# State space stage: the states of a chunk carried by another engine, two more drive products on GpSimd, side work placed anew

## The diff under test

- The copy of the last states is taken out of VectorE and given to ScalarE, which copies the pair that ended with unit Q-2 between the two halves of the decays of an odd unit Q.
- In each chunk the drive products of (tile 1, group 3) and (tile 5, group 1) move from VectorE to GpSimd: 14 instead of 16 on VectorE, 18 instead of 16 on GpSimd.
- `delta` starts 8 bytes later in its allocation.
- The tables that place side work are new: among others the RMS scale on ScalarE goes from unit 19 to 18, the RMS product on VectorE from 19 to 20, the outputs, convolutions, steps and gates by up to two units.

```diff
--- before.py
+++ after.py
@@ -1187,7 +1187,8 @@
     PHASE = 2
     DP = DT // 2
     MP = KT
-    ON_DVE = [gr % 2 == 1 for t in range(DT) for gr in range(GROUPS)]
+    TO_POOL = ((1, 3), (5, 1),)
+    ON_DVE = [gr % 2 == 1 and (t, gr) not in TO_POOL for t in range(DT) for gr in range(GROUPS)]
     DVE_GROUPS = 2
 
     def dve_inputs(n):
@@ -1224,7 +1225,7 @@
         rwide = sb("ssm_rwide", [P, ST, ROWS])
         normed = sb("ssm_normed", [ROWS, SW])
         bc = sb("ssm_bc", [P, 2 * 2 * GROUPS * SW + PHASE])[:, PHASE:].rearrange("p (b s g t) -> p b s g t", b=2, s=2, g=GROUPS)
-        delta = sb("ssm_delta", [P, DT, SW])
+        delta = sb("ssm_delta", [P, DT * SW + PHASE])[:, PHASE:].rearrange("p (t s) -> p t s", t=DT)
         du = sb("ssm_du", [P, 2, SW])
         rep = sb("ssm_rep", [P, 2, 2, J, SW])
         scan = sb("ssm_scan", [P, RING, J, SW])
@@ -1256,21 +1257,21 @@
 
 
         AT = {0: [("proj", 0), ("proj", 1)],
-              3: [("conv", 0)],
+              2: [("conv", 0)],
               4: [("proj", 2)],
-              6: [("conv", 1)],
-              7: [("proj", 3)],
-              9: [("conv", 2)],
-              10: [("conv", 3), ("out", 0)],
-              12: [("out", 1)],
+              5: [("conv", 1)],
+              7: [("conv", 2), ("proj", 3)],
+              10: [("conv", 3)],
+              12: [("out", 0)],
+              13: [("out", 1)],
               14: [("rows", 0)],
               17: [("square", 0), ("out", 2)],
               18: [("rms", 0)],
-              19: [("out", 3), ("gate", 0)],
-              20: [("step", 0)],
-              22: [("step", 1), ("gate", 1)],
-              23: [("step", 2)],
-              26: [("gate", 2)],
+              19: [("out", 3)],
+              20: [("step", 0), ("gate", 0)],
+              22: [("step", 1)],
+              24: [("gate", 1)],
+              26: [("step", 2), ("gate", 2)],
               28: [("step", 3), ("gate", 3)]}
         AHEAD = {"proj": 1, "conv": 1, "gate": 1, "rows": 1, "square": 1, "rms": 1, "step": 1, "out": -1}
         FIRST = (("proj", 0, 0), ("proj", 0, 1), ("conv", 0, 0), ("proj", 0, 2), ("conv", 0, 1), ("proj", 0, 3), ("conv", 0, 2), ("conv", 0, 3),
@@ -1299,13 +1300,13 @@
         def halves(kind, c, i):
             return bank(kind, c, i).rearrange("p (i t) -> p i t", i=2)
 
-        U_COPY, CONV_OUT, GATE_OUT = {2: 0, 3: 1, 6: 2, 10: 3}, {6: 0, 8: 1, 11: 2, 13: 3}, {23: 0, 27: 1, 28: 2, 30: 3}
-        SILU, ROWS_OUT, RMS, GATE_SILU, H_OUT = 15, 17, 19, 31, 12
+        U_COPY, CONV_OUT, GATE_OUT = {2: 0, 3: 1, 7: 2, 10: 3}, {5: 0, 7: 1, 10: 2, 12: 3}, {24: 0, 26: 1, 28: 2, 30: 3}
+        SILU, ROWS_OUT, RMS, GATE_SILU, H_OUT = 15, 17, 18, 31, 13
         LATE_GATE, LATE_STEP, LATE_SILU, LATE_DELTA = {2: 2, 4: 3}, {3: 2, 5: 3}, 5, {3: 2, 5: 3}
-        STEP_OUT = {23: 0, 24: 1, 27: 2, 29: 3}
-        NORMED = 19
-        DELTA = {23: 0, 24: 1, 27: 2, 30: 3}
-        OUT_COPY = {14: 0, 18: 1, 19: 2, 21: 3}
+        STEP_OUT = {23: 0, 25: 1, 27: 2, 29: 3}
+        NORMED = 20
+        DELTA = {23: 0, 25: 1, 27: 2, 30: 3}
+        OUT_COPY = {14: 0, 17: 1, 19: 2, 21: 3}
         GATE_Y, DRIVE, LAG = 3, 1, 2
 
         def drive(Q):
@@ -1712,6 +1713,13 @@
                     act.wait_ge(dve_input, dve_inputs(c * UNITS))
                 nc.scalar.copy(ps_b, bc[:, c % 2, 0, 1::2, :]).then_inc(b_set, 1)
 
+            def carry(Q):
+
+                t, gr = Q % UNITS // GROUPS, Q % GROUPS
+                pair = slice((Q - 1) % RING, Q % RING + 1)
+                act.wait_ge(scan_done, (Q + 1) * J)
+                nc.scalar.copy(state[:, t, gr - 1:gr + 1, :].unsqueeze(3), scan[:, pair, :, SW - 1:]).then_inc(carry_done, 1)
+
             def decays(c, q):
                 t, gr = q // GROUPS, q % GROUPS
                 Q, s = c * UNITS + q, c * DT + t
@@ -1725,6 +1733,8 @@
                         j = 2 * half + i
                         nc.scalar.activation(ps_decay[n % HALF_BANKS][:, i], rep[:, s % 2, 0, j, :], ACT.Exp,
                                              scale=amat[:, t, gr, j:j + 1]).then_inc(decay_done, 1)
+                    if half == 0 and Q % 2 and Q >= 3:
+                        carry(Q - 2)
 
             act.wait_ge(zeroed, 2)
             act.dma_start(win[:, :, DI:], d["win"].rearrange("(k p) m -> p k m", p=P)[:, :, DI:]).then_inc(g.win_in[1], 16)
@@ -1823,10 +1833,6 @@
                         dve.wait_ge(decay_done, Q * J + j + 2)
                     nc.vector.tensor_tensor_scan(drive(Q)[:, j, :], ps_decay[(2 * Q + j // 2) % HALF_BANKS][:, j % 2], drive(Q)[:, j, :],
                                                  state[:, t, gr, j:j + 1], ALU.mult, ALU.add).then_inc(scan_done, 1)
-                if gr % 2:
-                    dve.wait_ge(scan_done, (Q + 1) * J)
-                    pair = slice((Q - 1) % RING, Q % RING + 1)
-                    nc.vector.tensor_reduce(state[:, t, gr - 1:gr + 1, :], scan[:, pair, :, SW - 1:], AX.X, ALU.max).then_inc(carry_done, 1)
 
             def gate_y(s):
 
```

## The computation

```python
proj = hidden_states @ W_in.T
u, gate = split(proj, 2)
u = silu(depthwise_conv(u, conv_w, taps=4) + conv_b)
dt, Bm, Cm = split(u @ Wx.T, [32, 48])        # each then RMS-normed
delta = softplus(dt @ Wdt.T + dt_bias)
def step(state, (d_t, B_t, C_t, u_t)):
    dA = exp(d_t[..., None] * A)
    state = dA * state + (d_t * u_t)[..., None] * B_t[:, None, :]
    y_t = einsum('bdn,bn->bd', state, C_t)
    return state, y_t
y = (ys + u * D_param) * silu(gate)
return y @ W_out.T
```

## The kernel as it stood

| what | value |
|---|---|
| median of 3 runs | 1886.45 us (1873.71 to 1889.04) |
| profiled execution, its own time | 1893.53 us |
| its span | 1891.7 us |
| granted TensorE clock, mean | 0.856 |
| busy over the span | PE 83%, DVE 72%, ACT 58%, GpSimd (POOL) 49% |
| scans (L1824) | first at 859.5 us, last at 1763.2 us: 8 chunks of about 113 us |

### One profiled run, no edit

One profiled execution on the slowest core, in us unless ns is written; L12 is line 12 of the kernel. 1 busy time (PEld: TensorE's weight loads), 2 busy tenths in 40 slices (PEclk: granted clock), 3 DMA queues, 4 the chain that ended last, 5 costly groups with the idle time before them and its releaser, 6 DMA issues. The chain is left out here.

```text
span 1891.7 us, 24451 instructions
## 1 busy us (share of the span) xinstructions
PE 1578.7 (83%) x8168; PEld 864.5 (46%) x8168; DVE 1367.6 (72%) x2228; ACT 1100.9 (58%) x2090; POOL 921.0 (49%) x598
## 2 busy tenths in 40 slices
PE   6888999999959997588688898888988888755668
PEld 2531232322227443466365565565665656422432
DVE  3248888888336311407999999999999999999323
ACT  2323666666832010537787777778777776855128
POOL 0000000001006301346989898988989889899303
PEclk9865999999975599589799898898989999966679
DMA  6311000000048344925355554545455454554112
GB/s 232 152 52 65 3 3 3 3 3 3 3 125 304 124 132 156 323 72 117 88 118 120 118 127 103 132 103 123 112 129 118 101 127 98 124 117 106 43 69 90
DMA packets 152989, 195.79 MB, mean 103 GB/s; under 512 B 17907, under 2 KB 123139, under 8 KB 151198
## 3 DMA queue, kind: packets, MB, share of 16 engines
q1 hardware_dynamic: 143692, 167.19, 34.1%
q0 software_dynamic: 4608, 16.80, 2.4%
q10 hardware_dynamic: 4564, 10.24, 1.4%
HBM read 141.81 MB, written 52.37 MB: 103 GB/s over the span
## 5 line engine op out<-in xcount | busy, mean ns | idle before, releaser
L1824 DVE TENSOR_TENSOR_SCAN ssm_scan<-ssm_psum,ssm_state,ssm_scan 128x256 f32<-128x256 f32 x1024 | 676.7, 728 | 13.6 <-ACT ssm_psum L1726 13.6
L1455 POOL TENSOR_TENSOR ssm_scan<-ssm_scan,ssm_bc 128x1024 f32<-128x1024 f32 x256 | 510.9, 1997 | 94.3 <-DVE ssm_scan L1824 92.9
L1726 ACT ACTIVATE ssm_psum<-ssm_rep,ssm_a 128x256 f32<-128x256 f32 x1024 | 438.7, 468 | 195.7 <-DVE ssm_scan L1824 192.0
L641 ACT ACTIVATE att_probs<-att_psum 128x1024 f32<-128x1024 f32 x256 | 248.6, 1021 | 111.8 <-PE att_psum L577 111.6
L678 DVE TENSOR_REDUCE att_rowmax<-att_psum 128x1 f32<-128x512 f32 x448 | 278.4, 682 | 44.9 <-PE att_psum L559 44.5
L1432 POOL TENSOR_TENSOR ssm_scan<-ssm_rep,ssm_bc 128x1024 f32<-128x1024 f32 x128 | 255.5, 1996 | 22.8 <-PE ssm_psum L1558 13.4
L1558 PE MATMUL ssm_psum<-ssm_scan,ssm_select 128*32 128x256 f32 x2048 | 164.2, 422 | 93.6 <-POOL ssm_scan L1455 93.6
L530 POOL COPY att_v<-v_tokens 128x128 f32<-128x128 f32 x8 | 2.3, 291 | 335.4 <-ACT att_out L635 335.4
L559 PE MATMUL att_psum<-att_k,att_q 72*128 72x512 bf16 x448 | 162.0, 402 | 3.7 <-DVE att_rowmax L678 2.2
L1809 DVE TENSOR_TENSOR ssm_scan<-ssm_rep,ssm_psum 128x1024 f32<-128x1024 f32 x128 | 156.2, 1221 | 2.0 <-DMA ssm_rep<-drive_rows 1.4
L1536 PE MATMUL ssm_psum<-ssm_h,late_weights 128*128 128x256 f32 x512 | 136.9, 428 | 20.1 <-DVE ssm_delta L1798 15.8
(11 more groups left out here) (232 smaller groups left out, 1874.0 us busy)
## 6 DMA issues: line engine op xcount, KB each, us to landing
ssm_rep<-drive_rows SPq DMA_DIRECT2D x256, 256.0 KB, 4.8
qkv_wmod<-in_wmod SPq DMA_DIRECT2D x8, 1536.0 KB, 12.1
late_weights<-in_we SPq DMA_DIRECT2D x8, 1024.0 KB, 14.3
ssm_bc<-bc_rows SPq DMA_DIRECT2D x32, 256.0 KB, 4.9
drive_rows<-ssm_delta SPq DMA_DIRECT2D x64, 128.0 KB, 1.7
drive_rows<-ssm_du SPq DMA_DIRECT2D x64, 128.0 KB, 1.8
sorted_rows<-moe_zeros SPq DMA_DIRECT2D x1, 5888.0 KB, 19.3
moe_sorted<-sorted_rows SPq DMA_DIRECT2D x23, 256.0 KB, 3.4
```

Of the source, the lines that this page charges most:

```text
L641: nc.scalar.activation(probs[:, u % RING, :].rearrange("p (j t) -> p j t", j=2), ps_s[u % 2], ACT.Exp).then_inc(exp_done, 1)
L1455: nc.gpsimd.tensor_tensor(read(Q), drive(Q), bc[:, c % 2, 1, gr, :].unsqueeze(1).to_broadcast([P, J, SW]), ALU.mult).then_inc(read_done, 1)
L1726: nc.scalar.activation(ps_decay[n % HALF_BANKS][:, i], rep[:, s % 2, 0, j, :], ACT.Exp, scale=amat[:, t, gr, j:j + 1]).then_inc(decay_done, 1)
L1824: nc.vector.tensor_tensor_scan(drive(Q)[:, j, :], ps_decay[(2 * Q + j // 2) % HALF_BANKS][:, j % 2], drive(Q)[:, j, :], state[:, t, gr, j: ...
```

## On the chip

New time over old: 0.9744, so faster.

The changed kernel takes 1834.79 us, median of 4 runs (1829.14 to 1838.89), against 1883.62 us for the kernel before beside it: a ratio of 0.9744, with a 95% interval of 0.9691 to 0.9798. That is 49 us less. The forecast was 1842 us, within 1822 to 1868.

What follows compares the result with a forecast made beforehand. VectorE and GpSimd, level near 104 us of work a chunk, were taken to bound it. Up to 59 us leaving VectorE, less their stops for each other, gave 107.5 us a chunk, 44 us saved: 1842 us, range 1822 to 1868.

Steps and rivals of the forecast that it cites:

- Work taken from VectorE: On VectorE, 128 state copies at 0.20 us leave, 26 us, and 16 drive products at 1.22 us, 20 us.
- The wait before the RMS product: On VectorE, this wait mostly goes, as its input comes a unit earlier and it runs a unit later: up to 13 us.
- The copy itself waits for nothing new: On ScalarE, 16 copies a chunk at about 0.18 us take 3 us of some 25 us idle, with no new wait.
- VectorE and GpSimd are level, so they hold each other up: Both engines have about 104 us of work a chunk, are tied by the ring and stop for each other where work bunches.
- 107.5 us a chunk: Expected chunk time with VectorE and GpSimd both near 104 us: 5.5 us less a chunk, 44 us over eight.
- TensorE's busy share: TensorE gets no work from the change, but its busy share rises past 90%.
- GpSimd's work: GpSimd gains two drive products at 2.0 us per chunk, so its work goes from 100 to 104 us a chunk.
- a GpSimd that paces with its present idle time: Side case: GpSimd becomes the pacer and keeps its present idle time; the kernel takes near 1865 us.

## Looking back

### Why the time came out so, and where the prediction was right and wrong

**The main cause.** VectorE sets the pace of this stage, and the change takes work from it. Over the stage its busy time fell from 870.9 to 825.9 us, 45.0 of the 49.3 us by which the stage got shorter. The other 4.3 us are idle time, which fell from 32.8 to 28.5 us. In it two large items cancel, 11.6 us less before the RMS product (the one that scales the normed rows) and 12.1 us more for ScalarE; what is left is about the 4.4 us of small gaps in front of the 128 reduces that copied the states, which went with them. Each kernel of the study splits the same way (us, stage from the first to the last scan; idle is length less VectorE's busy time; the last column is VectorE's waits for ScalarE):

| kernel | stage | VectorE busy | VectorE idle | waits for ScalarE |
|---|---|---|---|---|
| before | 903.7 | 870.9 | 32.8 | 17.1 |
| whole change | 854.4 | 825.9 | 28.5 | 29.2 |
| change without the copies on ScalarE | 878.0 | 852.8 | 25.2 | 20.5 |
| change without the two drive products | 879.3 | 844.4 | 34.9 | 35.6 |
| change without the new placement | 876.7 | 829.1 | 47.6 | 33.3 |
| change without the offset of delta | 855.0 | 825.3 | 29.7 | 28.5 |
| copies on ScalarE alone | 885.2 | 844.9 | 40.3 | 29.6 |
| new placement alone | 899.7 | 870.9 | 28.8 | 24.7 |

(The waits for ScalarE can be a little above the idle time, as records of neighbours overlap.) Each row is one trace. Against them stand the medians of the timed runs: median less stage is 979 to 984 us in all eight kernels, so the stage lengths hold to some 4 us, and a difference as small as 4 us is not sure.

**Work taken from VectorE: right.** The prediction put the state copies at 26 us, small gaps included, and the two drive products per chunk at 20 us, 46 in all. Measured: taking the copies off VectorE lowered its work by 26.0 us on the kernel before and by 26.9 us in the rest of the change; the two products were worth 18.5 us. That the 26 agree is in part chance: the 128 reduces of 0.167 us are 21.4 us of work and the gaps before them 4.4 us of idle time. The rest of the work is mostly in the drive products, which take 1.19 us in the record where the reduces are gone and 1.22 where they are there, so the copies were worth about 30 us. Drive product and reduce in the kernel before, 840 to 1772 us (busy us, mean ns, idle before it):

```profile
L1809 DVE TENSOR_TENSOR ssm_scan<-ssm_rep,ssm_psum 128x1024 f32<-128x1024 f32 x128 | 156.2, 1221 | 2.0 <-DMA ssm_rep<-drive_rows 1.4 <-issue 0.3 <-PE ssm_psum L1558 0.3
...
L1829 DVE TENSOR_REDUCE ssm_state<-ssm_scan 128x8 f32<-128x8 f32 x128 | 21.4, 167 | 4.4
```

**The wait before the RMS product: right that it goes; alone it brought little.** The prediction counted up to 13 us for seven chunks. It was 11.6 us in the stage and is zero after. But the new placement alone shortened the stage by only 4.0 us, with a ratio of 0.9978 that can't be told from 1: VectorE's waits for ScalarE rose from 17.1 to 24.7 us. In the other parts' company the same placement is worth 22.3 us (876.7 to 854.4), and the wait of 12.5 us that it removes there is gained.

**"The copy itself waits for nothing new", with ScalarE idle for some 25 us a chunk: this step failed.** The copies did find room on ScalarE, but the prediction charged nothing for what they do to its timing. ScalarE had idle time on average, 194 us before the decays alone over the stage before, but not where VectorE needs it. Twice a chunk a silu stands in its queue between two table loads, 1.28 + 1.91 + 1.28 us, and no decay is made in that time; VectorE then runs out of decays. Before, it stood 0.34 us behind one of the two and 0.90 behind the other; after, 1.10 and 1.15. These two places (8.6 us over the stage before, 15.5 after) make about 7 of the 12.1 us by which the waits for ScalarE grew. They belong to the copies: in mid-stage VectorE stood 0.90 us at one place and 0.34 to 0.70 at the other in all three kernels with the copies on VectorE, and 1.15 and 0.87 to 1.10 in all five with them on ScalarE, whether or not the two drive products had moved. Putting the copies on ScalarE raised VectorE's waits for it in each of the three comparisons: 17.1 to 29.6 us on the kernel before, 24.7 to 35.6 with the new placement (and `delta` moved), 20.5 to 29.2 with placement and drive products. Alone the copies therefore gained 18.5 us (ratio 0.9912, 0.9881 to 0.9943) of the 30 they took off VectorE. How much of this is the copies' own 0.19 us in ScalarE's queue, and how much that VectorE arrives sooner, was not separated. The copies made a new wait elsewhere too: GpSimd's product with C may start only when the copies of earlier units are done, and after the change it stood 13.1 us for them, up to 4.0 at a time. VectorE did not wait for GpSimd, so this cost nothing that shows.

**"VectorE and GpSimd are level, so they hold each other up": wrong cause for a loss of about the right size.** The prediction expected about 15 us of 59 to be lost because GpSimd would have as much work as VectorE. That the forecast came near in spite of this is luck. GpSimd did rise to 97.2% busy, yet VectorE didn't wait for it once in the stage. With all odd drive products back on VectorE, GpSimd had 27 us less to do and the stage got 24.9 us longer. With `delta` at its old place GpSimd had 4.4 us more to do and the stage was 0.6 us longer. What held the gain down was ScalarE: 12.1 us more of waiting, about as much as the 11.6 us saved at the RMS product. Two engines at 97% were not two pacers here; GpSimd issues its drive product two units ahead, and with the whole change VectorE never waited for one. The prediction's 107.5 us a chunk came out at 106.8 (854.4 over 8), and in mid-stage at 105.9 (from the scan behind a silu at 1331.52 us to the same one at 1437.39). TensorE's busy share rose to 88.9% in mid-stage, not past 90 as foreseen.

**GpSimd's work** rose from 797 to 819 us and not by the 32 us of 16 products at 2.0. The 8 bytes by which `delta` was moved shorten its 64 du products (delta times u) from 0.726 to 0.639 us, which is 4.4 us of it (823.1 us with `delta` at its old place). The other 6 us are not taken apart. The prediction had passed over this line of the diff; it changed the time by nothing that can be measured.

**The total.** 46 us of work and gaps, a wait of 13 us and a loss of 15 us to GpSimd gave 44. Measured were 45.0 of work, 4.4 of gaps, a wait of 11.6 us and a loss of 12.1 us to ScalarE, 49 in all. The forecast of 1842 us was 7 us above the 1835 measured. One of its side cases does not follow from its own terms: a GpSimd that paces with its present idle time (13 us of 113 a chunk) and 104 us of work needs 117 us a chunk, which is slower than before and not near 1865 us.

**Left open.** Why the placement is worth 4 us alone and 22 us beside the others isn't settled in full: 12.5 of the 22.3 us are the wait before the RMS product, 4.1 waits for ScalarE, the rest small waits and slightly longer records. Undone one by one, the three parts cost 23.6, 24.9 and 22.3 us, 70.8 together, more than the 49.3 they give. The table shows which parts lean on each other. The copies bring about the same in any company: 18.5 us alone, 20.4 with the placement, 23.6 with placement and drive products. The placement and the two drive products need each other: beside the copies, the drive products bring 8.5 us with the old placement (885.2 to 876.7) and 24.9 with the new one, and the placement brings 5.9 us without them (885.2 to 879.3) and 22.3 with them. (`delta` had moved in some of these kernels, worth 0.6 us.) Part of the way is seen: with the new placement ScalarE stands about 11 us for TensorE's gate product as long as all odd drive products are on VectorE (10.9 and 11.1 us), 4.4 and 4.8 us once two have moved, and VectorE then waits less for the step sizes that come behind it. What makes TensorE earlier there is open.

### What to carry to other kernels

Where one engine paces a stage, sum up what leaves it: here its work fell by 45 us where 46 were counted. Then look at which engine feeds it in order, and for the longest block in that engine's queue: an engine with a quarter of its time idle can still be late, and small work put on it can cost waits of the pacing engine that its idle share doesn't show (12 us here). Judge a change made of several parts by taking each out of the whole, and by the work and the idle time of the pacing engine apart: singly the new placement looks like nothing (ratio 0.998), and taken out of the whole it costs 22 us. Then take out pairs, to see which parts need each other.

### What was unexpected in the profile

- GpSimd's product of two 128x256 tiles took 0.726 us with `delta` at the start of its allocation and 0.639 us with it 8 bytes later. The long one came back with the offset undone alone (0.727), the short one stayed with only the copies moved back (0.639). Why 8 bytes matter is not shown.
- The start of the stage lay between 843.8 and 862.5 us in eight profiled executions whose code ahead of it is the same. A difference of two spans is uncertain by that much; the stage's own length agreed with the medians of the timed runs to some 4 us.
- The mean granted clock of TensorE over the stage went from 0.88 to 0.91 (of 2.4 GHz), and to 0.97 between 1350 and 1550 us, while TensorE was a little busier (86.6% to 88.9% of that stretch). No wait of VectorE after the change was for TensorE, and before it only the 11.6 us at the RMS product and 0.3 us more were. What the clock adds to those, or to ScalarE's waits for TensorE, was not separated.
